# Two graph layers on one core: clamp, pack and evacuation two half row blocks ahead in place of one

## The edit

The helper `ahead(turn, r)` names the half row block two further on, in the next turn where needed. `clamp`, `pack` and `evacuate` are called with it in each step of the three bodies, where they had been called for the half row block one further on. Ahead of the loop `pack` runs for two half row blocks (it ran for one), and `evacuate(0, 1)` stands there too. `clamp(0, 0)` and `clamp(0, 1)` stood ahead of the loop already.

```diff
--- before.py
+++ after.py
@@ -259,6 +259,14 @@
         SIGN_AT, SPREAD_AT, SPLIT_AT = ((0, 1), (2, 3)), (0, 4), (2, 5)
         MULTIPLY_AT, COPY_AT, STORE_AT, ADD_AT = ((3, 4), (6, 7)), (4, 7), (7, 1), (2, 3)
 
+        AHEAD = 2
+
+        def ahead(turn, r):
+
+            if r + AHEAD < 2 * NB:
+                return turn, r + AHEAD
+            return None if last_turn(turn) else (turn + 1, r + AHEAD - 2 * NB)
+
         def first(turn):
             return isinstance(turn, int) and turn == 0
 
@@ -523,11 +531,8 @@
                     elif turn:
                         chain.n = count[0] + (TURNS - 2) * LINKS
                     for r in range(2 * NB):
-                        if r < 2 * NB - 1:
-                            if not (first(turn) and r == 0):
-                                clamp(turn, r + 1)
-                        elif not last_turn(turn):
-                            clamp(turn + 1, 0)
+                        if ahead(turn, r):
+                            clamp(*ahead(turn, r))
                         unpack(turn, r)
                         if r % 2 == 1:
                             keep(turn, r // 2)
@@ -690,10 +695,8 @@
                 def body(turn, pairs=()):
                     for r in range(2 * NB):
                         pair_products(pairs, r)
-                        if r < 2 * NB - 1:
-                            pack(turn, r + 1)
-                        elif not last_turn(turn):
-                            pack(turn + 1, 0)
+                        if ahead(turn, r):
+                            pack(*ahead(turn, r))
                         if first(turn) and r < 2:
                             pe.wait_ge(h_ready[r], 1)
                         multiply(turn, r)
@@ -713,7 +716,8 @@
                             if r == MULTIPLY_AT[n][half]:
                                 multiply_pair(sup, j, half)
 
-                pack(0, 0)
+                for r in range(AHEAD):
+                    pack(0, r)
                 turns(pe, body)
                 pe.wait_ge(w_cat_ready, 1)
                 multiply1(pe, 0, 0, 2, 1)
@@ -835,10 +839,8 @@
                 def body(turn, pairs=()):
                     sup = turn - 1
                     for r in range(2 * NB):
-                        if r < 2 * NB - 1:
-                            evacuate(turn, r + 1)
-                        elif not last_turn(turn):
-                            evacuate(turn + 1, 0)
+                        if ahead(turn, r):
+                            evacuate(*ahead(turn, r))
                         pair_copies(pairs, r)
                         if first(turn) and r == 0:
                             for stage, k in ((2, 1), (3, 1)):
@@ -882,6 +884,7 @@
                 evacuate(0, 0)
                 for stage, k in ((2, 0), (1, 1), (3, 0)):
                     norm_early(stage, k)
+                evacuate(0, 1)
                 def between():
 
                     store_pair(NE - 1, 1)
```

## What the kernel has to compute

```python
N, D = 8192, 64            # adj: (N, N) int32 of 0 and 1, about 0.1% ones
h = jnp.maximum(_layernorm(x), 0.0)
x = x + jnp.matmul((adj == 1).astype(x.dtype), h) + h

h = jnp.maximum(_layernorm(x), 0.0)
wh = h @ weight_w                                   # (64, 64)
e = (wh @ a_src)[:, None] + (wh @ a_dst)[None, :]   # a_src, a_dst from weight_a
e = leaky_relu(e, 0.01)
attention = softmax(where(adj > 0, e, -1e9), axis=1)
x = x + attention @ wh + bias
```

## The kernel as it stood

| | |
|---|---|
| time, median of 3 runs | 1454.83 us (1452.05 to 1456.51) |
| time of the profiled execution | 1459.2 us |
| its span in the profile | 1457.4 us |
| TensorE busy | 1259.6 us (86%) |
| VectorE busy | 1156.1 us (79%) |
| ScalarE busy | 857.6 us (59%) |
| mean DMA rate over the span | 200 GB/s (293.20 MB moved) |

### Profiler output for the unedited kernel

One profiled execution on the slowest core, in us unless ns is written; L12 is line 12 of the kernel. 1 busy time (PEld: TensorE's weight loads), 2 busy tenths in 40 slices (PEclk: granted clock), 3 DMA queues, 4 the chain that ended last, 5 costly groups with the idle time before them and its releaser, 6 DMA issues. The chain is left out here.

```text
span 1457.4 us, 43332 instructions
## 1 busy us (share of the span) xinstructions
PE 1259.6 (86%) x16613; PEld 1213.5 (83%) x16613; DVE 1156.1 (79%) x2248; ACT 857.6 (59%) x1519; POOL 365.8 (25%) x486
## 2 busy tenths in 40 slices
PE   0677887798889889886887799999999999999997
PEld 0676777688778788886777789999999998999997
DVE  7888888889899998997788667787887766676664
ACT  3222222444553544452222789999899999898992
POOL 3224423325525453554234320000000000000000
PEclk9889999899999899998898899999999999999999
DMA  7799999998899899898999010000100000000000
GB/s 251 299 388 396 403 386 364 348 372 314 347 367 336 320 354 376 314 363 310 391 381 349 20 31 23 23 22 24 39 17 16 16 2 16 16 16 17 2 9 10
DMA packets 77601, 293.20 MB, mean 201 GB/s; under 512 B 31280, under 2 KB 41648, under 8 KB 44736
## 3 DMA queue, kind: packets, MB, share of 16 engines
q1 hardware_dynamic: 55456, 283.17, 51.1%
q10 hardware_dynamic: 22048, 8.64, 2.2%
HBM read 283.20 MB, written 8.59 MB: 200 GB/s over the span
## 5 line engine op out<-in xcount | busy, mean ns | idle before, releaser
L360 PE MATMUL psum<-gparts,arena 128*128 128x195 bf16 x7168 | 619.6, 248 | 14.1 <-issue 13.0
L360 PEld LDWEIGHTS psum<-gparts,arena 128*128 128x128 fp8e4 x7168 | 616.8, 98 | 16.6 <-issue 15.6
L309 ACT ACTIVATE arena<-arena,d_col 128x512 int8<-128x512 f32 x896 | 554.2, 708 | 50.9 <-DVE arena L341 47.2
L640 PE MATMUL psum<-arena 128*128 128x192 bf16 x4096 | 403.0, 263 | 31.9 <-DVE arena L458 27.3
L640 PEld LDWEIGHTS psum<-arena 128*128 128x128 fp8e4 x4096 | 371.2, 105 | 40.8 <-issue 34.2
L446 DVE TENSOR_SCALAR arena<-arena 128x2048 fp8e4<-128x2048 int32 x256 | 331.1, 1318 | 65.8 <-DMA arena<-adj 59.7
L626 PEld LDWEIGHTS psum<-pack,arena 128*128 128x128 fp8e4 x4096 | 115.5, 96 | 139.2 <-issue 137.8
L626 PE MATMUL psum<-pack,arena 128*128 128x16 bf16 x4096 | 122.0, 170 | 124.6 <-DVE arena L446 124.1
L770 ACT ACTIVATE arena<-psum 128x512 uint16<-128x512 f32 x128 | 75.9, 593 | 253.5 <-PE psum L626 243.0
L341 DVE TENSOR_TENSOR arena<-arena 128x2048 uint16<-128x2048 uint16 x112 | 141.4, 1263 | 51.0 <-ACT arena L309 44.7
L317 DVE TENSOR_SCALAR arena<-words 128x512 uint16 (+1 forms) x448 | 97.9, 292 | 95.1 <-PE psum L360 90.6
(11 more groups left out here) (108 smaller groups left out, 717.1 us busy)
## 6 DMA issues: line engine op xcount, KB each, us to landing
arena<-adj SPq DMA_DIRECT2D x256, 1024.0 KB, 8.2
arena<-s_row SPq DMA_DIRECT2D x16, 256.0 KB, 3.4
partial_sums<-gparts ACTq DMA_DIRECT2D x17, 130.0 KB, 7.6
arena<-partial_sums SPq DMA_DIRECT2D x8, 260.0 KB, 2.7
arena<-x ACTq DMA_DIRECT2D x16, 128.0 KB, 18.5
x_rows<-arena ACTq DMA_DIRECT2D x16, 128.0 KB, 10.5
wh_rows<-arena ACTq DMA_DIRECT2D x16, 128.0 KB, 12.6
gparts<-s_row SPq DMA_DIRECT2D x16, 128.0 KB, 4.1
```

The costliest lines, as they stand in the source:

```text
L309: last = nc.scalar.activation(sign[:, h % 2, k, :], s_rows[:, par, :], ACT.Sign, bias=d_col[:, t:t + 1])
L360: last = nc.tensor.matmul(psum[:, 4 * par + b, g * 3 * DE:(g + 1) * 3 * DE], m[:, slot, (h % 2) * HC + k, b * P:(b + 1) * P].bitcast(FP8), ...
L640: last = nc.tensor.matmul(psum[:, bank, 0:3 * D], m8[:, t, :], h_parts[:, tt, :, :].rearrange("p c d -> p (c d)"), start=(tt == 0), stop=( ...
```

## Expected

DMA and VectorE were both taken to bound the first stage, with slack on ScalarE and TensorE. Sum: 1454.8 - 5.4 - 4.3 + 2.8 + 4.0 = 1451.9, so 1452 us, range 1444 to 1462.

## On the chip

Slower: a run takes 0.9% more time than it did.

| | before | after |
|---|---|---|
| time, median | 1455.32 us (1452.05 to 1456.51, 4 runs) | 1468.6 us (1467.04 to 1469.9, 4 runs) |
| ratio to before | | 1.009, 95% interval 1.007 to 1.0111 |
| time and span of the profiled execution | 1459.2 and 1457.4 us | 1469.9 and 1468.0 us |
| VectorE busy | 1156.1 us | 1158.5 us |

The change costs 13.3 us, and every engine executes as many instructions as before. TensorE's busy time is 1264.6 us against 1259.6 us. The granted clock does not set the two kernels apart: its mean is 0.945 to 0.952 in the four runs of the change, and 0.944 to 0.958 in 19 runs of the kernel before. The first view is the change's windows, with the columns of the earlier trace rows; the first row answers to the first one there.

A forecast was written before the change was run, and what follows sets the result against it.

The forecast's parts named there:

- In the steady state the diff only relabels.: First stage, steady state: engine order stays alike and every bank or buffer wait keeps its distance but one, the unpack's.
- The held-back loads, priced at 0.5 us a turn, 4 us in all.: Eight pair-work turns: adjacency load behind SyncE's sign wait is held back about 5 us, costing VectorE 4 us in all.
- the strongest way to the other side: Eight pair-work turns: held-back loads starve clamps 2 us each, +16 us not +4, 1464 us; slower by over 0.3%: 0.19.
- The stall in turn 13, 5.4 us off.: At 683.12 us: the unpack's single 5.37 us wait goes, its evacuation being issued a half block earlier; 5.4 us off.
- The start, 4.3 us off.: Kernel start: third clamp moves from 45.87 us to before the first unpack at 41.60 us, DMA-bound stretch following; 4.3 us off.
- One more half row block to unpack and multiply behind the last clamp, 2.8 us.: Behind the last clamp: one more half block left to unpack and multiply, 2.80 us on TensorE given back.

## Afterwards

### Why the prediction was wrong

The kernel became 13.3 us slower (1468.6 against 1455.3 us, ratio 1.009, 1.007 to 1.0111); 1452 us with a range of 1444 to 1462 us had been predicted. The main cause is SyncE's order of issue. In turns 5 to 12, the eight with pair work, SyncE waits for ScalarE's signs of the turn before, then issues the pairs' row loads, then the turn's adjacency loads. Clamping two half row blocks ahead frees the buffers for the first two adjacency loads before those signs are finished, and SyncE, which issues in order, stands at the wait for them: 56.7 us in all against 17.3 us. These loads are issued 5.7 and 4.7 us after their buffers came free (medians, against 0.2 us), the DMA engines run empty (a share of 0.01 over 2 us in one such place), and VectorE waits 27.4 us for adjacency data in these turns where it had waited 14.2 us. With the pairs' row loads moved behind the second adjacency load, and the rest of the change kept, the kernel took 1454.5 us, the time of the kernel before (ratio 0.9996). In the kernel before, holding back the first two loads alone, by 7.4 and 6.8 us in the median, made 1484.7 us. The same move of the row loads without the change gave 1456.3 us (ratio 1.0003).

Step by step:

- **"In the steady state the diff only relabels."** The prediction let only two things change, the wait of the unpack and the place of SyncE's wait for the signs. Outside the pair work the times bear this out: each of turns 1 to 4 takes as long as before within 1.1 us. But there is one more wait whose distance changed: the evacuation waits until the packed words two row blocks back have been kept, and now reaches that wait a half row block earlier. From 60 us to the end of the first stage ScalarE waits there 8.9 us in 7 places with the change, 0.6 us before, and 0.6 us with the row loads moved, so it is not shown to cost anything by itself.
- **The held-back loads, priced at 0.5 us a turn, 4 us in all.** This is the step that failed. The mechanism was named rightly, and the lag of about 5 us too; its price was a guess, which leaned on two transfers still being under way during the lag. In the place looked at these two last to about 453 us, and the next load comes at 457.7 us. By the ratios of the change without and with the move of the row loads (1.009 and 0.9996) the held loads cost about 0.94%, 13.7 us, or 2.0 us in each of the seven turns with such a wait. That is the price of the strongest way to the other side that the prediction named (2 us a turn, 1464 us). The two traces have 420.8 and 404.1 us for the eight turns. Of the 16.7 us between the forecast and the measured time, this term is 9.7 us.
- **The stall in turn 13, 5.4 us off.** VectorE's wait of 5.37 us for an evacuation was to go. Held. The wait is gone, and turn 13, the first behind the pair work, is 5.6 us shorter in the trace (51.0 to 45.4 us). All three traces of kernels that clamp one half row block ahead have this wait (5.37, 6.68 and 9.40 us), both with two lack it.
- **The start, 4.3 us off.** The third clamp of the kernel was to come earlier, and the loads behind it with it. The gain did not come, so this step missed too. The third clamp starts 4.2 us earlier (41.63 against 45.87 us), the fourth 2.3 us (49.80 against 52.07), the sixth 0.6 us (60.51 against 61.08), and the last clamp of turn 4 starts 0.3 us later (249.0 us against 248.7; the kernel before with only the row loads moved has 246.8, so single traces settle it to 2 us at best). VectorE was already fully busy there, so a clamp pulled forward pushed the unpack and the normalisation back; and ScalarE, in order, waited with the evacuation of the new clamp ahead of a copy that VectorE's next step needed, which left VectorE idle for 2.80 us where it had been idle for 1.17 us.
- **One more half row block to unpack and multiply behind the last clamp, 2.8 us.** About right. From the start of the last clamp to the first matmul of the second stage the kernel before takes 11.3 us (799.8 to 811.1) and the change 14.8 us (805.4 to 820.2), so 3.5 us.

With what was measured, the sum reads -5.6 + 0 + 3.5 + 13.7 = 11.6 us, against 13.3 us in the medians. The last term is taken from the measured times, so the sum tests only the other three. Without it they come to -2.1 us, as the stall that goes and the longer tail partly cancel. The change with the row loads moved measured a ratio of 0.9996, with an interval of 0.9976 to 1.0017, which is -3.5 to +2.5 us, so the two agree. What a lag of a given size costs was not measured apart. Nor was the stall of turn 13 taken away by itself: its 5.6 us rest on the traces.

The Trainium skill, page "DMA: Bandwidth & Descriptors", section "Issuing engines are not separate DMA queues", says that transfers started by different engines run on the same 16 DMA engines, and that spreading them only saves issue time. By that, row loads issued from another engine would add no bandwidth. They need not, since what was lost here is the issue order of SyncE and not bandwidth; no run here issued them from another engine, so whether such a split does as well as the move is not shown.

### What to carry to other kernels

When a stage is pulled ahead, list every queue that its semaphore releases, the one that issues the loads above all, and look what else that queue waits for in order: any wait placed to fit the old distance is now met too early. A load behind a foreign wait can cost once the transfers in flight end before it is issued, so lay the end of the last one in flight beside the issue of the next before pricing it. And look for idle time at the new place of work that is pulled forward: here, on an engine that had none at the start, it gained nothing.

### What the runs showed of the hardware

The ring of four buffers of 1 MB was a small cushion. With two loads in flight when a free buffer first went without its load (452.0 us), the DMA share was 0.40 over 452 to 454 us and 0.01 over 454 to 456 us. A few microseconds after the gap the stream ran at 421 GB/s for 34 us, with a DMA share of 1.02, where the mean over the eight turns is 335 GB/s:

```profile
462.00:496.00 34.00, 28.64 (x411) 27.20 (x409) 28.84 (x61) 15.75 (x35) 13.02 (x16) 0.90 1.02 421
```

Within these 34 us VectorE still waited for data four times, 0.42 to 0.97 us each, for example:

```profile
471.92 1.23 DVE L454 TENSOR_SCALAR arena<-arena 128x2048 fp8e4<-128x2048 int32 x1 [0.94 <-DMA arena<-adj]
```

VectorE itself was busy 371 of 409 us in these turns before the change, so it had little idle time to win the waits back from.

The Trainium skill, page "DMA: Bandwidth & Descriptors", section "Where 436 GB/s comes from", puts the ceiling of the fabric into the on-chip memory at 435 GB/s; the 421 GB/s of this trace fit that. For loads from the chip's main memory the same section has a lower limit bind, about 358 GB/s per core. Here, with one core in use, the 421 GB/s over 34 us and the 387 GB/s over 140 us lie above it, and the measurement decides. A stream that is already close to the ceiling whenever it has buffers has little left to catch up with.
